# A four-layer perceiver: small operations of the normed loops on GpSimd, folded head weights and sums through memory in the masked attentions

**Profiler page.** The page is one execution under the profiler, slowest core; times in us unless marked ns, Lnnn a source line. Parts: engine busy times, 40 slices in busy tenths (PEclk is TensorE's granted clock), DMA queues, the critical chain, the costliest instruction groups (busy, mean ns, idle before and its releaser), DMA issues. The chain is left out here.

```text
span 3398.1 us, 34475 instructions
## 1 busy us (share of the span) xinstructions
PE 2928.2 (86%) x10306; PEld 1460.1 (43%) x10306; DVE 2306.3 (68%) x3705; ACT 1661.5 (49%) x3370; POOL 1177.2 (35%) x992
## 2 busy tenths in 40 slices
PE   7999999999798989999961349898967799999897
PEld 3344444443456654444440123333334344444564
DVE  4688888888265536888737657888876378885243
ACT  2555555555243225666620137676742166665243
POOL 0023333335200003666615004666761046665002
PEclk9999999999999989999985669999978799999998
DMA  2100000000060011110010100000000210100301
GB/s 109 38 0 20 20 20 20 20 0 11 18 177 1 1 71 41 40 40 30 1 64 12 40 10 20 11 11 11 1 18 29 84 51 30 40 30 1 115 1 44
DMA packets 73482, 110.50 MB, mean 33 GB/s; under 512 B 15792, under 2 KB 61776, under 8 KB 71888
## 3 DMA queue, kind: packets, MB, share of 16 engines
q1 hardware_dynamic: 73296, 108.29, 9.9%
HBM read 107.23 MB, written 1.05 MB: 32 GB/s over the span
## 5 line engine op out<-in xcount | busy, mean ns | idle before, releaser
L814 POOL TENSOR_TENSOR acc<-acc,probs 128x512 f32<-128x512 f32 (+2 forms) x768 | 982.3, 1279 | 739.9 <-ACT probs L635 708.5
L532 PE MATMUL psum<-probs,ctx_rows 128*128 128x512 f32 (+1 forms) x1248 | 634.1, 594 | 16.6 <-ACT probs L635 6.8
L515 PE MATMUL psum<-QT,ctxT 128*128 128x512 f32 (+1 forms) x1248 | 634.0, 594 | 3.2 <-PEq L56 1.9
L716 DVE TENSOR_TENSOR probs<-probs,psum 128x512 f32<-128x512 f32 (+2 forms) x832 | 557.7, 675 | 10.4 <-PE psum L556 10.1
L659 ACT COPY probs<-psum 128x512 f32<-128x512 f32 (+2 forms) x624 | 364.7, 585 | 275.4 <-PE psum L515 271.1
L470 PE MATMUL psum<-wk_sb,ctxT 128*128 128x512 f32 (+1 forms) x832 | 388.9, 595 | 11.9 <-ACT ksq L586 10.7
L532 PEld LDWEIGHTS psum<-probs,ctx_rows 128*128 128x128 f32 (+1 forms) x1248 | 234.1, 190 | 320.6 <-issue 283.7
L740 DVE SCALAR_TENSOR_TENSOR top<-psum,hidden,top 128x512 f32<-128x512 f32 (+1 forms) x384 | 287.5, 749 | 121.8 <-ACT probs L659 118.9
L586 ACT ACTIVATE ksq<-psum 128x1024 f32<-128x1024 f32 (+1 forms) x208 | 212.7, 1023 | 281.9 <-PE psum L470 281.0
L811 POOL COPY acc<-probs 128x512 f32<-128x512 f32 x64 | 39.5, 618 | 839.3 <-ACT probs L635 839.3
L635 ACT ACTIVATE probs<-probs,hidden 128x512 f32<-128x512 f32 (+1 forms) x416 | 299.0, 723 | 56.6 <-DVE probs L716 54.6
(11 more groups left out here) (440 smaller groups left out, 3888.7 us busy)
## 6 DMA issues: line engine op xcount, KB each, us to landing
ctx_rows<-in_ctx_rows SPq DMA_DIRECT2D x24, 832.0 KB, 4.6
ctxT<-in_ctx_T SPq DMA_DIRECT2D x24, 800.5 KB, 4.9
ctxT<-in_ctx_T SPq DMA_DIRECT2D x8, 792.5 KB, 4.3
wq_sb<-in_L_xattn_Wq SPq DMA_DIRECT2D x3, 2048.0 KB, 7.6
wo_sb<-in_L_xattn_Wo SPq DMA_DIRECT2D x3, 2048.0 KB, 9.9
wd<-in_L_ffn_wd SPq DMA_DIRECT2D x1, 3072.0 KB, 12.0
w_q<-in_L_attn_w_aq SPq DMA_DIRECT2D x8, 256.0 KB, 3.2
w_o<-in_L_attn_w_ao SPq DMA_DIRECT2D x1, 2048.0 KB, 10.4
```

The lines of the kernel that those rows point to most:

```text
L515: nc.tensor.matmul(M.bank[i % BANKS][0:m, :], key, M.QT[:, s, HG * (g % U):HG * (g % U + 1), :], start=True, stop=True).then_inc(S["scored ...
L532: last = nc.tensor.matmul(M.bank[V_BANKS[g % len(V_BANKS)]], rows[0:m, s % 2, t, :], probs[0:m, j % RING, :], start=t == 0, stop=t == NT - 1)
L716: nc.vector.tensor_tensor(x, x, M.bank[M_BANKS[g % len(M_BANKS)]][0:m, :], ALU.subtract).then_inc(S["shifted"], 1)
L814: nc.gpsimd.tensor_tensor(a, a, x, ALU.add).then_inc(S["summed"], 1)
```

**Timings so far.**

- time, median of 3: 3398.93 us (3394.53 to 3399.92)
- profiled execution: 3399.84 us, its span 3398.1 us
- TensorE busy: 2928.2 us, 86%
- VectorE busy: 2306.3 us, 68%
- ScalarE busy: 1661.5 us, 49%
- GpSimd busy: 1177.2 us, 35%
- HBM traffic: 32 GB/s over the span

**Reference program.**

```python
# layers 1 and 3 ("masked"): 16 heads of 128, 8 key/value heads shared by 2 heads each
q = (layernorm(x) @ Wq).heads(16); k = (ctx @ Wk).heads(8); v = (ctx @ Wv).heads(8)
p = softmax(where(mask, q @ k.T * 128 ** -0.5, -1e30))
x = x + (p @ v).merge() @ Wo
# layer 0 ("normed"): q and k of each head pass an rmsnorm first, 16 key heads of 128
# layer 2 ("normed"): layernorm of q and k in each head, 16 heads of 16
```

**Patch.** In layers 1 and 3 Wq is multiplied with the key weight of each head, and the value weight with Wo, once, in the layernorm stage; the four raw weights are loaded one block earlier (before the expert block of layer 0, before the feed-forward block of layer 2). The query stage then has one product for a head, and the output stage adds up all heads in PSUM. In the masked loop the inverse sums go to a buffer in memory and come back on all partitions, and the division is done two steps later. In the normed loops the refinement of the inverse root goes from VectorE to GpSimd, with other instructions; in layer 2 so do the placing of the inverse sums (`apart`) and the adding of the two halves to the output.

```diff
+class FoldedWeights:
+    BANKS = 6
+    def __init__(self, nc, M, A, layer):
...
+        for sem, dst, src in ((0, self.wkT, A[layer + "_WkT"]), (0, self.wqT, A[layer + "_WqT"]), (1, self.wvT, A[layer + "_WvT"]),
+                              (1, self.wo, A[layer + "_Wo"].rearrange("(h p) m -> p h m", p=P))):
+            nc.sync.dma_start(dst[:, :, :], src).then_inc(self.arrived[sem], 16)
+        self.items = [(k, h) for k in range(KD) for h in range(0, HEADS, 4)]
+        self.count = len(self.items) + HEADS // 2
...
+    def multiply(self, pe, S):
+        for n in range(self.count):
+            if n >= self.BANKS:
+                pe.wait_ge(S["fold_kept"], n - self.BANKS + 1)
...
+            if n < len(self.items):
+                k, h = self.items[n]
+                for j in range(4):
+                    last = nc.tensor.matmul(self.bank(n)[:, j * P:(j + 1) * P], self.wqT[:, h + j, k * P:(k + 1) * P],
+                                            self.wkT[:, (h + j) * self.kv // HEADS, :], start=True, stop=True)
+            else:
+                h = 2 * (n - len(self.items))
...
+                for j in range(2):
+                    last = nc.tensor.matmul(self.bank(n)[:, j * DIM:(j + 1) * DIM], self.wvT[:, (h + j) * self.kv // HEADS, :],
+                                            self.wo[:, h + j, :], start=True, stop=True)
+            last.then_inc(S["folded"], 1)
...
 # layernorm, TensorE ahead of its transposes; ScalarE after the root
+                if fold:
+                    fold.multiply(pe, S)
...
+                if fold:
+                    fold.keep(act, S)
...
 # head_queries, TensorE
+            for h in range(HEADS):
+                if h >= RING:
+                    kept(pe, h - RING)
+                for k in range(KD):
+                    last = nc.tensor.matmul(M.bank[2 + h % RING], F.qk[:, k, h, :], M.XNT[:, k, :], start=k == 0, stop=k == KD - 1)
...
 # context_columns, the DMA queue
+                def spread_rest(g):
+                    sp.wait_ge(S["rest_ready"], g + 1)
+                    if g >= 2:
+                        sp.wait_ge(S["divided"], g - 1)
+                    sp.dma_start(beside[g % 2], rest[:, g % 2, :]).then_inc(S["rest_stored"], 16)
+                    sp.wait_ge(S["rest_stored"], 16 * (g + 1))
+                    sp.dma_start(inverse[:, g % 2, :], beside[g % 2].rearrange("p b -> (p b)").unsqueeze(0).broadcast_to([P, N])).then_inc(S["rest_loaded"], 16)
...
 # TensorE
                     g = due(i, NT + VAL + 3)
-                    if g is not None:
+                    if g is not None and kind != "mask":
                         pe.wait_ge(S["rest_ready"], g + 1)
...
 # VectorE
-                    s = key_stats(i, 3 if dca else 2)
-                    if s is not None:
-                        inverse_root(s)
...
-                    g = due(i, NT + VAL + 4)
+                    g = due(i, NT + VAL + DIVIDE)
                     if g is not None:
-                        dve.wait_ge(S["rest_spread"], g + 1)
+                        if kind == "mask":
+                            dve.wait_ge(S["rest_loaded"], 16 * (g + 1))
+                        else:
+                            dve.wait_ge(S["rest_spread"], g + 1)
...
+                            x = M.QT[:, g // U, HG * (g % U):HG * (g % U + 1), :].rearrange("p (b e) q -> p b e q", e=2)
+                            nc.vector.tensor_tensor(x, x, inverse[:, g % 2, :].rearrange("p (e q b) -> p b e q", b=4, e=2),
+                                                    ALU.mult).then_inc(S["divided"], 1)
...
 # GpSimd
+                def inverse_root(s):
+                    y, v, x = (z[:, s % SLOTS, :, :] for z in (rk, var, aid))
+                    pool.wait_ge(S["root_ready"], s + 1)
+                    step(nc.gpsimd.tensor_scalar(x, v, EPS * WIDTH, -0.5 / WIDTH, ALU.add, ALU.mult))
+                    step(nc.gpsimd.tensor_tensor(x, x, y, ALU.mult))
+                    step(nc.gpsimd.tensor_tensor(x, x, y, ALU.mult))
+                    step(nc.gpsimd.tensor_scalar(x, x, 1.5, None, ALU.add))
+                    nc.gpsimd.tensor_tensor(y, y, x, ALU.mult).then_inc(S["scaled"], 1)
...
+                    s = key_stats(i, 3 if dca else 2)
+                    if s is not None:
+                        inverse_root(s)
...
+                        nc.gpsimd.tensor_tensor(apart[:, g % 2, :, :], rest[:, g % 2, :].unsqueeze(2).broadcast_to([P, 4, 32]),
+                                                pair[:, :].unsqueeze(1).broadcast_to([P, 4, 32]),
+                                                ALU.mult).then_inc(S["rest_ready"], 1)
...
+                        step(nc.gpsimd.tensor_tensor(o, o, x[:, 0:SEQ], ALU.add))
+                        nc.gpsimd.tensor_tensor(o, o, x[:, SEQ:P], ALU.add).then_inc(S["joined"], 1)
...
+def folded_heads_out(nc, M, F, by_head):
+            for t in range(TILES):
+                for h in range(HEADS):
+                    last = nc.tensor.matmul(M.bank[t][:, 0:DIM], by_head[:, h, t * P:(t + 1) * P], F.vo[:, h, :], start=h == 0,
+                                            stop=h == HEADS - 1)
```

More of the change, by code:

```diff
@@ L102, in refine, with layernorm @@
     step(nc.vector.tensor_tensor(y, y, t, ALU.mult))
-def layernorm(nc, M, residual_in=None):
+def layernorm(nc, M, fold=None):
     with ExitStack() as ctx:
@@ L111, in layernorm @@
         var = ctx.enter_context(nc.sbuf_tensor(unique("ln_var"), [P, 2, TILES], F32))
-        with stage(nc, "ln_step", "ln_var", "ln_root", "ln_ready", "ln_turned") as (block, S):
+        with stage(nc, "ln_step", "ln_var", "ln_root", "ln_ready", "ln_turned", "folded", "fold_kept") as (block, S):
             @block.vector
@@ L145, in _ @@
                     nc.scalar.copy(M.XNT[:, k, :], M.bank[k][:, :])
[L152 to L200, removed]
@@ new lines, with sb, bank, keep @@
+class FoldedWeights:
+    BANKS = 6
+    def __init__(self, nc, M, A, layer):
+        self.nc, self.M = nc, M
+        self.kv = A[layer + "_Wk"].shape[1] // HD
+        self.stack, self.raw, self.semaphores = ExitStack(), ExitStack(), ExitStack()
+        def sb(name, shape, where):
+            return where.enter_context(nc.sbuf_tensor(unique(name), shape, F32, side="right"))
+        self.qk, self.vo = sb("w_qk", [P, KD, HEADS, CDIM], self.stack), sb("w_vo", [P, HEADS, DIM], self.stack)
+        self.wqT, self.wkT = sb("wqT", [P, HEADS, DIM], self.raw), sb("wkT", [P, self.kv, CDIM], self.raw)
+        self.wvT, self.wo = sb("wvT", [P, self.kv, CDIM], self.raw), sb("wo", [P, HEADS, DIM], self.raw)
+        self.arrived = [self.semaphores.enter_context(nc.semaphore(unique("fold_in"))) for _ in range(2)]
+        for sem, dst, src in ((0, self.wkT, A[layer + "_WkT"]), (0, self.wqT, A[layer + "_WqT"]), (1, self.wvT, A[layer + "_WvT"]),
[3 more added lines that the diff above has]
+        self.count = len(self.items) + HEADS // 2
+    def bank(self, n):
+        return self.M.bank[2 + n % self.BANKS]
+    def multiply(self, pe, S):
+        nc = self.nc
+        for n in range(self.count):
+            if n >= self.BANKS:
+                pe.wait_ge(S["fold_kept"], n - self.BANKS + 1)
+            if n == 0:
+                pe.wait_ge(self.arrived[0], 32)
+            if n < len(self.items):
[5 more added lines that the diff above has]
+                h = 2 * (n - len(self.items))
+                if h == 0:
+                    pe.wait_ge(self.arrived[1], 32)
+                for j in range(2):
+                    last = nc.tensor.matmul(self.bank(n)[:, j * DIM:(j + 1) * DIM], self.wvT[:, (h + j) * self.kv // HEADS, :],
+                                            self.wo[:, h + j, :], start=True, stop=True)
+            last.then_inc(S["folded"], 1)
+    def keep(self, act, S):
+        for n in range(self.count):
+            act.wait_ge(S["folded"], n + 1)
+            if n < len(self.items):
+                k, h = self.items[n]
+                dst = self.qk[:, k, h:h + 4, :].rearrange("p h c -> p (h c)")
+            else:
+                h = 2 * (n - len(self.items))
+                dst = self.vo[:, h:h + 2, :].rearrange("p h m -> p (h m)")
+            self.nc.scalar.copy(dst, self.bank(n)).then_inc(S["fold_kept"], 1)
+    def folded(self):
+        for sem in self.arrived:
+            self.nc.sync.sem_clear(sem)
+        release_later(self.semaphores)
+        self.raw.close()
@@ new lines, in head_queries, with kept, _ @@
+def head_queries(nc, M, F, source):
+    RING = 4
+    layernorm(nc, M, F)
+    F.folded()
+    with stage(nc, "projected", "by_act", "by_dve") as (block, S):
+        def kept(engine, h):
+            engine.wait_ge(S["by_act"] if h % 2 else S["by_dve"], h // 2 + 1)
+        @block.sync
+        def _(sp):
+            source.issue()
+        @block.tensor
+        def _(pe):
+            for h in range(HEADS):
[3 more added lines that the diff above has]
```

(111 more changed lines are left out.)

6 lines of the change are left out of this document (4 added, 2 removed).

**Estimate beforehand.** TensorE was taken to pace the masked loops, VectorE to be the tighter engine in layer 2's normed loop. Terms 14 + 56 - 20 - 10 + 37 + 16 = 93 us gave 3306 us, 8 times in 10 between 3260 and 3352.

**Effect.** New time over old: 0.9846, so faster.

The changed kernel takes 3345.45 us, median of four runs (3341.03 to 3346.43), against 3397.15 for the kernel before in the same comparison: ratio 0.9846, 95% interval 0.9835 to 0.9858. That is 51.7 us less. The forecast was 3306 us with a range of 3260 to 3352, so the time lies in the range, near its slow end, and the gain is a little over half of the 93 us that the sum gave.

A forecast was written before the change was run, and what follows sets the result against it.

The forecast's parts named there:

- the small work taken off VectorE in the normed layers: Normed loops: refinement, and in layer 2 small sums, moved to GpSimd; 37 us in layer 2 plus 16 in layer 0.
- the four products left out: Query and output stages of both masked layers: folding removes one product from each stage, some 14 us each, 56 us gained.
- multiplying the weights: Layernorm stage of the masked layers: TensorE's folding costs 10 us a layer beyond what the statistics hide, 20 us back.
- The freed transposes of the masked loop: Masked loops: four transposes removed from each of 16 groups in 2 layers, 0.44 us of TensorE each time, 14 us gained.
- this should give back about that gap: Layer 2's normed loop: moving refinement and small sums to GpSimd returns TensorE's 4.66 us idle in each of 8 batches, 37 us.
- The 16 us for layer 0: Layer 0's normed loop, where TensorE has more work: moving the refinement gains 2 us a batch, 16 us.
- The loads ahead of the feed-forward block of layer 2: Last block of layer 2: early weight loads queue ahead of the block's own loads, costing 10 us.
- The way to a loss that the prediction names: VectorE waits 4 us in each of 32 masked groups, GpSimd delays layer 2's keys; 128 us lost, about 3410; slower 0.05.

**Why the prediction was half right.**

The forecast was 93 us less than before, the measured gain 51.7. The main cause of this gain is the folding of the weights in the two masked layers; with the weights unfolded alone the kernel took 3379.2 us instead of 3345.5. What fell short is the small work taken off VectorE in the normed layers, 16.4 us instead of 53.

**Where the gain comes from: the folded weights of the masked layers.** With the weights unfolded and all else kept, the masked layers took 499.2 and 498.9 us instead of 474.5 and 474.9: 24.7 and 24.0 us, against a gain of 25.6 and 24.5. The prediction had taken the folding as 56 us for the four products left out, less 20 for multiplying the weights, 36 net; it is 48.7. The 20 us were right: TensorE's folding takes 14.1 us in layer 1 (1240.51 to 1254.64), and the transposes behind it start 10.3 us later after the statistics than before (14.1 us instead of 3.8). Mis-sized were the products, 14 us each: the query stage of layer 1 fell from 44.6 us (1253.70 to about 1298.3) to 27.7, the output stage from 45.7 to 30.7. Left out was a wait of 3.9 us for the weights, which now are there early.

**The freed transposes of the masked loop gave nothing.** In the masked loop the sums of a group were spread again by four transposes, which held TensorE for 0.44 us. The prediction counted 14 us, 0.44 for each of 32 groups. The mechanism in the loop was right to the hundredth: a group went from 24.07 to 23.63 us, with TensorE busy throughout in both. What failed is that the sum stopped at the loop. At its end nothing hides the way through memory, and the last two groups of each layer wait for it, VectorE 2.63 and 5.44 us in layer 1. With the transposes put back alone the kernel took 3342.5 us, and the masked layers the same 474.7 and 474.8: 5.6 us won in the loop of layer 3, 5.7 lost behind it. Of this loss 4.7 us (4.2 in layer 1) are the longer way from the last sums to the output stage.

**Layer 2: the wait moved to another engine, and what was won is shorter products.** The prediction gave back a whole gap of TensorE, 4.66 us, in each of 8 batches, 37 us; it was 14.4. The step that failed is "this should give back about that gap". The gap was there six times and not eight, and its cause was read rightly in the main: with the four-instruction refinement put back on VectorE alone, TensorE's waits of 4.7 us and 12.5 us of the layer's time came back. (The prediction gave its steps 1.37 us and more; of the four instructions two took that, beside GpSimd's sums, and the others 0.37.) But the waiting did not go. Over the whole stretch of layer 2, before and after (start, end, length, TensorE's busy time; then weight loads, VectorE, ScalarE, GpSimd, the granted clock and DMA):

```profile
1935.70:2535.00 599.30, 493.05 (x2940) 207.32 (x2940) 460.30 (x855) 367.30 (x792) 313.98 (x312) 0.88 0.05 15
1907.70:2492.60 584.90, 479.31 (x2940) 201.25 (x2940) 406.51 (x776) 365.46 (x793) 350.92 (x400) 0.91 0.05 15
```

TensorE stood idle for 106.3 us before and 105.6 after. Its busy time for the same instructions fell by 13.7 us, nearly all of the 14.4; with the refinement back it was 488.7 us, 9.4 of the 12.5. Most of this is in the score products, before, after, and with the refinement back on VectorE:

```profile
L515 PE MATMUL psum<-QT,keysT 128*128 128x512 f32 (+1 forms) x416 | 229.1, 635 | 0.0
L583 PE MATMUL psum<-QT,keysT 128*128 128x512 f32 (+1 forms) x416 | 220.1, 612 | 0.0
L583 PE MATMUL psum<-QT,keysT 128*128 128x512 f32 (+1 forms) x416 | 228.0, 632 | 0.0
```

Behind the old gap of 4.66 us two score products took 1.92 and 1.61 us instead of 1.02. The granted clock had fallen while TensorE stood in the gap, from 1.00 (2312 to 2314 us) to 0.50 (2316 to 2320), that is from 2.4 GHz to the lower of its two levels, 1.2. Over 2050 to 2350 us the granted clock rose from 0.95 to 0.99 of 2.4 GHz, and it was 0.96 with the refinement back on VectorE.

The waits that took the gap's place are for GpSimd. It takes 3.3 us for the refinement (2213.50 to 2216.79), two running sums wait behind it, and in the seven steps of a batch with scaled keys each step then gives it 2.4 us (a sum of 1.27, two scalings of 0.6) where TensorE needs 1.8 (2226.26 to 2228.06). So TensorE waits for scaled keys, 12.9 us in some five batches. In the steady loop a batch fell from some 61.7 to 59.0 us, TensorE's idle time in it only from 5.1 to 4.2. At the loop's start and end, TensorE waits longer for GpSimd, which is behind with its work: 7.38 us instead of 5.65 for the first scaled keys, 12.7 instead of 6.4 for the last sums (12.4 with the refinement back, so this comes with the small sums). That takes back 8.0 us.

That GpSimd limits the steady loop is shown by moving its work: with one of the two scalings on VectorE, layer 2 took 575.4 us instead of 584.9; with the scalings ahead of the sums 592.7, at full clock, because then the sums hold up ScalarE. TensorE's clock does not set the pace there any more: one batch of the changed kernel at a granted clock of 0.97 took the same 58.97 us, with 56.2 us of TensorE, as its neighbours at 1.00 with 54.8. With the refinement back on VectorE it still did: a batch took 60.5 us at 0.98 and 61.4 at 0.94. Even with the halved scaling some waiting for GpSimd remains (8.6 us), and how far the layer can fall was not tried.

**Layer 0: no gap, no gain.** The 16 us for layer 0 had no row of their own; a gain of 2 us a batch was assumed. In layer 2 VectorE's four instructions took 1.46, 1.37, 0.37 and 0.37 us; here, in the timeline before:

```profile
313.01 0.36 DVE L696 TENSOR_TENSOR key_aid<-rk 128x208 f32<-128x208 f32 x1
313.41 0.37 DVE L697 SCALAR_TENSOR_TENSOR key_aid<-key_var,key_aid 128x208 f32<-128x208 f32 x1
313.81 0.38 DVE L698 SCALAR_TENSOR_TENSOR key_aid<-key_aid,rk 128x208 f32<-128x208 f32 x1
314.22 0.38 DVE L699 SCALAR_TENSOR_TENSOR rk<-rk,key_aid 128x208 f32<-128x208 f32 x1
...
409.01 0.36 DVE L696 TENSOR_TENSOR key_aid<-rk 128x208 f32<-128x208 f32 x1
```

They take 1.6 us in all, and the next batch comes 96.00 us later. After the change:

```profile
311.11 0.36 POOL L862 TENSOR_SCALAR key_aid<-key_var 128x208 f32<-128x208 f32 x1 [2.72 <-ACT rk L712]
...
407.12 0.36 POOL L862 TENSOR_SCALAR key_aid<-key_var 128x208 f32<-128x208 f32 x1 [2.72 <-ACT rk L712]
```

With 96.01 us the batch lasts as long as before. The layer gained 2.0 us, and 918.1 became 920.4 with the refinement back. In the six traces with the refinement on GpSimd the layer took 917.1 to 919.0 us, so the gain is hardly larger than this spread.

**The loads ahead of the feed-forward block of layer 2 cost what was said**, 12.3 us against 10. With the four weights loaded behind the block's own, and nothing else changed, the block took 41.9 us instead of 54.8 and the kernel 3330.5.

So a right total for the masked layers, 50 us, came by luck, of two errors that cancelled (the folding 13 us too low, the transposes 14 too high). The missing 41 us of the forecast are mostly the normed layers: 23 us of layer 2 and 14 of layer 0. The way to a loss that the prediction names, a wait of 4 us for memory in each of 32 groups, was not seen: there are four such waits, 16.0 us together. Its sum is also wrong: 128 us lost and nothing won in layer 2 would have given some 3470 to 3485 us, not 3410.

**What to carry to other kernels.**

Price work moved off an engine by the wait it causes, not by its duration, and in the place where it stands: the same four instructions were worth 12.5 us in one loop and about 2 in another. Then add up the engine that takes the work over the same stretch; if it has more to do per step than the engine you want to free, the wait only changes its name. Compare the waiting engine's idle time and its busy time, each by itself: here the idle time stayed, and the products became shorter. A transfer that hides in a loop is bare at the loop's end, and a prefetch belongs behind the loads of the block it is issued in, if it still comes in time.

**What the runs showed of the hardware.**

VectorE and GpSimd held each other up where VectorE read two operands from SBUF. In layer 2 before, VectorE's instructions on 128x208 numbers took 1.46 and 1.37 us beside 2.67 us of GpSimd's sums, and 0.37 us after these had ended:

```profile
2311.62 2.67 POOL L814 TENSOR_TENSOR acc<-acc,probs 128x512 f32<-128x512 f32 x2 [2.01 <-ACT probs L635]
2311.66 1.46 DVE L696 TENSOR_TENSOR key_aid<-rk 128x208 f32<-128x208 f32 x1
2313.15 1.37 DVE L697 SCALAR_TENSOR_TENSOR key_aid<-key_var,key_aid 128x208 f32<-128x208 f32 x1
2314.56 0.37 DVE L698 SCALAR_TENSOR_TENSOR key_aid<-key_aid,rk 128x208 f32<-128x208 f32 x1
```

In the masked loop after, with both operands of the division in SBUF, either engine can be the one that waits. A sum of GpSimd, otherwise 1.27 us and at most 1.284 in layer 1's loop before, took 2.25 us beside a division of 1.09 (1649.44); a division took 2.14 us beside GpSimd's sums (1665.30), and 1.07 with GpSimd idle (1682.90). The Trainium skill (SBUF — State Buffer, section "SBUF: two separate sides") calls the port pair that both share "an exclusive lock, not a bandwidth split", taken by whichever starts first for its whole instruction, and names VectorE with two SBUF inputs among the cases. The traces agree: the delayed sum lost 0.98 us, most of the division's 1.09, and the delayed division 1.07 us of a sum's 1.27.

With one operand in PSUM the division had taken 0.68 us. That it now takes 1.07 even with GpSimd idle is not this lock, nor two SBUF operands as such: in layer 0 another VectorE instruction on 128x512 numbers, `top<-probs,top`, took 0.69 us with both in SBUF and GpSimd idle (400.58, kernel before). The division now reads the inverse sums in steps of four numbers; whether that is the reason was not tried.

An issue of a load can itself take long: right behind the issues of four loads of some 5 MB, that of a small load took 8.44 us, and 0.39 us when it came ahead of them. What held it was not traced.
